# Strassen-like autoencoder kernel: negations at half steps, spread pass-0 sums, first blocks in halves, last block summed on chip

### Which function is being tuned?

```python
# B = 2048 rows, L = 2, D = 1024, F = 4096, all float32
f = relu(einsum('bld,ldf->bf', x, W_enc) + b_enc)
x_hat = einsum('bf,lfd->bld', f, W_dec) + b_dec
```

### What does the change do?

The points at which ScalarE negates loaded blocks are now numbered in half steps, and lie between two half roundings or after both; several move later by half a step to a step, and GpSimd's adding and keeping DMAs move with them. The copies that begin pass 0's sums in DRAM go out every second step instead of every step, with the blocks in another order. The first block of each operand is loaded as two halves, x's by SyncE and the weight's by ScalarE's queue. For the last product, the two output blocks under it are loaded onto the chip early, VectorE adds the PSUM banks to them tile by tile, and SyncE stores 256 KB pieces as they are made, in place of two adding DMAs of 1 MB.

```diff
--- before.py
+++ after.py
@@ -51,6 +51,8 @@
 
 OUTERS = len(PASSES) * len(OUTER)
 PRODUCTS = OUTERS * POSITIONS
+
+LAST_BLOCK = (OUTERS - 1, "12")
 AT = {"11": (0, 0), "12": (0, 1), "21": (1, 0), "22": (1, 1)}
 
 
@@ -146,9 +148,10 @@
 
 FIRST, TERMS_BEFORE, TERMS, KEPT, KEPT_BEFORE = counts()
 
-NEG_AT = {(0, "11"): (-1, 1), (1, "11"): (-1, 1), (1, "12"): (-1, 1), (0, "21"): (-1, 3),
-          (0, "12"): (-1, 4), (1, "22"): (-1, 4), (0, "22"): (-1, 5), (1, "21"): (-1, 5)}
-NEG_ORDER = sorted(((u + NEG_AT[side, b][0]) * POSITIONS + NEG_AT[side, b][1], list(NEG_AT).index((side, b)), u, side, b)
+
+NEG_AT = {(0, "11"): (-1, 2), (1, "11"): (-1, 3), (1, "12"): (-1, 4), (0, "21"): (-1, 6),
+          (0, "12"): (-1, 8), (1, "22"): (-1, 9), (0, "22"): (-1, 11), (1, "21"): (-1, 12)}
+NEG_ORDER = sorted(((u + NEG_AT[side, b][0]) * 2 * POSITIONS + NEG_AT[side, b][1], list(NEG_AT).index((side, b)), u, side, b)
                    for u in range(OUTERS) for side, b in NEG_AT if recipe(u, side)[1][1])
 NEG_COUNT = {(u, side, b): i + 1 for i, (_, _, u, side, b) in enumerate(NEG_ORDER)}
 
@@ -186,7 +189,7 @@
             for b in range(2):
                 stored_before[u, b, s] = stores[b, s]
                 adds[b, s] += 16 if kind == "enc" and o == O7 else 0
-            for how, b, c in outputs_of(u):
+            for how, b, c in outputs_of(u) if (u, s) != LAST_BLOCK else []:
                 plain, final = stores[b, s]
                 stores[b, s] = (plain, final + 16) if how == ONTO else (plain + 16, final)
                 if kind == "dec":
@@ -208,6 +211,8 @@
         (kind, half), o = what(u)
         for i, (how, b, c) in enumerate(outputs_of(u)):
             for s in SUBS:
+                if (u, s) == LAST_BLOCK:
+                    continue
                 evac = u * POSITIONS + LAST_PART[s] + 1
                 later = 2 + 2 * i if kind == "enc" and o == O7 else 1
                 at.setdefault(evac + later, []).append((u, how, b, c, s))
@@ -218,12 +223,12 @@
 FINISH_ORDER = [job for step in sorted(OUTPUT_AT) for job in OUTPUT_AT[step] if job[1] == FINISH]
 FINISHED = {(u, b, s): (i + 1) * NT for i, (u, how, b, c, s) in enumerate(FINISH_ORDER)}
 
-PRE_STEPS = {(0, 0): (1, 1), (1, 0): (1, 1), (1, 1): (7 * POSITIONS + 1, 1), (0, 2): (9 * POSITIONS, 3),
+PRE_STEPS = {(0, 0): (1, 2), (1, 0): (2, 2), (1, 1): (7 * POSITIONS + 1, 1), (0, 2): (9 * POSITIONS, 3),
              (1, 2): (9 * POSITIONS + 1, 3), (1, 3): (11 * POSITIONS, 3), (0, 3): (16 * POSITIONS, 3)}
 PRE_PASSES = [[0, 2, 3], [0, 1, 2, 3]]
 PRE_AT = {}
 for (side, p), (first, apart) in PRE_STEPS.items():
-    for i, b in enumerate(A_BLOCKS):
+    for i, b in enumerate(("11", "21" if side == 0 else "12", "12" if side == 0 else "22", "22" if side == 0 else "21")):
         PRE_AT.setdefault(first + i * apart, []).append((p, side, b))
 STEPS = PRODUCTS + 12
 
@@ -267,6 +272,7 @@
         pre_copied = [{b: sem(f"pre_copied{side}_{b}") for b in AT} for side in range(2)]
         pre_added = [{b: sem(f"pre_added{side}_{b}") for b in AT} for side in range(2)]
         biases_loaded = sem("biases_loaded")
+        first_half = [sem("a_first_half"), sem("w_first_half")]
         negated = sem("negated")
         a_summed = sem("a_summed")
         w_summed = sem("w_summed")
@@ -278,6 +284,9 @@
         act_evacs = sem("act_evacs")
         dve_evacs = sem("dve_evacs")
         finished = sem("finished")
+        tail_loaded = [sem(f"tail_loaded{i}") for i in range(2)]
+        tail_summed = sem("tail_summed")
+        tail_stored = sem("tail_stored")
 
         def slot(side, u, b):
             return raw[side][:, SLOT[side][u][b], :]
@@ -368,6 +377,11 @@
                 return source(u, 1, "R", b), ["B11", "B22"]
             return source(u, 0, "S1", b), ["A21", "A22"]
 
+        def tail(i):
+
+            side, name = ((0, "spare"), (1, "spare0"))[i]
+            return raw[side][:, SLOT[side][OUTERS - 1][name], :], outputs_of(OUTERS - 1)[i][2]
+
         block = ctx.enter_context(nc.Block())
 
         @block.sync
@@ -396,7 +410,9 @@
                 wait_source(sp, p * len(OUTER), side, terms[0], b)
                 sp.dma_start(to, source(p * len(OUTER), side, terms[0], b)).then_inc(pre_copied[side][b], 16)
 
-            for side, b in ((0, "11"), (1, "11"), (0, "12"), (1, "21"), (0, "21"), (1, "12"), (1, "22"), (0, "22")):
+            sp.dma_start(a_raw[:, 0, :HALF], xT[0, 0, 0, 0, :, :HALF]).then_inc(first_half[0], 16)
+            sp.dma_start(a_raw[:, 0, HALF:], xT[0, 0, 0, 0, :, HALF:]).then_inc(loaded[0][0], 16)
+            for side, b in ((0, "12"), (1, "21"), (0, "21"), (1, "12"), (1, "22"), (0, "22")):
                 load(0, side, b)
             for step in range(STEPS):
                 u, pos = divmod(step, POSITIONS)
@@ -426,6 +442,21 @@
                         store(*job)
                 for p, side, b in PRE_AT.get(step, []):
                     copy_pre(p, side, b)
+                if step == PRODUCTS - 5:
+                    sp.wait_ge(a_split, chunks(OUTERS - 2, 6))
+                    sp.wait_ge(w_split, chunks(OUTERS - 2, 6))
+                    for i in range(2):
+                        to, c = tail(i)
+                        (o, b), (_, s) = {"22": (O5, 1 - main_buffer(OUTERS - 1)), "21": (O4, main_buffer(OUTERS - 1))}[c], LAST_BLOCK
+                        wait_stored(sp, b, s, STORED[of_outer(OUTERS - 1, o), b, s])
+                        sp.dma_start(to, result(OUTERS - 1, c, s)).then_inc(tail_loaded[i], 16)
+            for n in range(NT):
+                for i in range(2):
+                    at, c = tail(i)
+                    cols = slice(n * N, (n + 1) * N)
+                    sp.wait_ge(tail_summed, 2 * n + i + 1)
+                    sp.dma_start(result(OUTERS - 1, c, LAST_BLOCK[1])[:, cols], at[:, cols]).then_inc(tail_stored, 16)
+            sp.wait_ge(tail_stored, 16 * NT * 2)
             for b in range(2):
                 for s in SUBS:
                     wait_stored(sp, b, s, STORED[OUTERS - 1, b, s])
@@ -491,24 +522,26 @@
                 if pos == 1:
                     add_term(v, 0, "11")
                     add_term(v, 1, "11")
+                if pos == 2:
                     add_term(v, 1, "12")
                 if pos == 3:
                     keep(v, 0, "11")
                     keep(v, 1, "11")
-                    keep(v, 1, "12")
                     add_term(v, 0, "21")
                 if pos == 4:
+                    keep(v, 1, "12")
                     add_term(v, 0, "12")
+                if pos == 5:
                     add_term(v, 1, "22")
-                if pos == 5:
                     keep(v, 0, "21")
                     add_term(v, 0, "22")
+                if pos == 6:
                     add_term(v, 1, "21")
-                if pos == 6:
                     keep(v, 0, "12")
                     keep(v, 1, "22")
                 if pos == 0 and u > 0:
                     keep(u, 0, "22")
+                if pos == 1 and u > 0:
                     keep(u, 1, "21")
                 q = step - 3
                 w, sub = q // POSITIONS, SUB_OF[q % POSITIONS]
@@ -539,10 +572,14 @@
                 cols = slice(c * HALF, (c + 1) * HALF)
                 if t >= RING:
                     act.wait_ge(tiles_done, tile_done(t - RING, NT - 1))
-                if c == 0:
+                if q == 0 and c == 0:
+                    act.wait_ge(first_half[0], 16)
+                elif c == 0 or q == 0:
                     wait_operand_a(u, pos)
                 act.activation(a_hi[:, r, :], slot(0, u, A_OF[pos])[:, cols], ACT.Copy).then_inc(a_hi_made, 1)
-                if c == 0:
+                if q == 0 and c == 0:
+                    act.wait_ge(first_half[1], 16)
+                elif c == 0 or q == 0:
                     wait_operand_w(u, pos)
                 act.activation(w_hi[:, r, :], slot(1, u, W_OF[pos])[:, cols], ACT.Copy).then_inc(w_hi_made, 1)
 
@@ -570,26 +607,33 @@
                     else:
                         act.activation(tile, tile, ACT.Identity, bias=b_dec_cols[:, at:at + 1]).then_inc(finished, 1)
 
+            def negations(at):
+                for when, _, u, side, b in NEG_ORDER:
+                    if when == at:
+                        negate(u, side, b)
+
             def negate(u, side, b):
                 act.wait_ge(loaded[side][SLOT[side][u][b]], FIRST[side, u, b])
                 act.activation(slot(side, u, b), slot(side, u, b), ACT.Copy, scale=-1.0).then_inc(negated, 1)
 
+            act.dma_start(w_raw[:, 0, :HALF], w_enc[0, 0, 0, 0, 0, :, :HALF]).then_inc(first_half[1], 16)
+            act.dma_start(w_raw[:, 0, HALF:], w_enc[0, 0, 0, 0, 0, :, HALF:]).then_inc(loaded[1][0], 16)
             act.dma_start(b_enc_cols[:, :], b_enc[:, :]).then_inc(biases_loaded, 16)
             act.dma_start(b_dec_cols[:, :], b_dec[:, :]).then_inc(biases_loaded, 16)
             for step in range(STEPS):
                 if step < PRODUCTS:
```

(17 more changed lines are left out.)

### What did one profiled run look like?

The page is one execution under the profiler, slowest core; times in us unless marked ns, Lnnn a source line. Parts: engine busy times, 40 slices in busy tenths (PEclk is TensorE's granted clock), DMA queues, the critical chain, the costliest instruction groups (busy, mean ns, idle before and its releaser), DMA issues.

```text
span 2193.1 us, 23155 instructions
## 1 busy us (share of the span) xinstructions
PE 2143.7 (98%) x9408; PEld 1770.4 (81%) x9408; DVE 1774.2 (81%) x1336; ACT 1140.4 (52%) x1125; POOL 173.0 (8%) x216
## 2 busy tenths in 40 slices
PE   8989999999999999999999999999999999999996
PEld 6867888888887888888888888888888887888875
DVE  7669889877868988897778789889867877988792
ACT  4456544565745544355575645566444554444542
POOL 0010000010100010000000110001000110000100
PEclk9999999999999999999999999999999999999998
DMA  9999665997998999586895998788784799579966
GB/s 350 306 298 346 165 204 160 312 304 240 294 303 273 353 275 284 179 262 211 238 316 166 327 341 241 230 248 232 229 242 139 230 306 273 162 184 249 242 140 118
DMA packets 72138, 546.80 MB, mean 249 GB/s; under 512 B 8608, under 2 KB 8608, under 8 KB 8608
## 3 DMA queue, kind: packets, MB, share of 16 engines
q0 software_dynamic: 30528, 222.31, 46.1%
q1 hardware_dynamic: 41216, 322.98, 37.4%
q10 hardware_dynamic: 288, 0.02, 0.0%
HBM read 406.87 MB, written 188.74 MB: 272 GB/s over the span
## 4 chain that ended last, share of the span: by engine, by line
PE 79%; DMA 8%; issue 6%; DVE 5%; ACT 1%; POOL 0%; SPq 0%; POOLq 0%; DVEq 0%; ACTq 0%
PE ps L711 26%; PE ps L713 26%; PE ps L712 26%; DMA w_raw<-w_enc 4%; DMA w_raw<-w_dec 2%; DVE w_lo L610 1%; DVE a_lo L602 1%; DMA a_raw<-f_raw 1%; DMA w_raw<-w_pre 1%; DVE quarter L679 1%; DVE a_raw L633 1%; ACT a_hi L544 0%; DVE a_raw L631 0%; POOL x_hat L473 0%; DVE w_raw L647 0%
## 5 line engine op out<-in xcount | busy, mean ns | idle before, releaser
L711 PE MATMUL ps<-a_hi,w_hi 128*128 128x512 f32 x3136 | 1224.5, 390 | 32.9 <-issue 21.1
L712 PE MATMUL ps<-a_lo,w_hi 128*128 128x512 f32 x3136 | 1223.1, 390 | 0.0
L713 PE MATMUL ps<-a_hi,w_lo 128*128 128x512 f32 x3136 | 1222.8, 390 | 0.0
L544 ACT ACTIVATE a_hi<-a_raw 128x1024 fp32r<-128x1024 f32 x392 | 414.3, 1057 | 690.2 <-PE ps L713 686.1
L602 DVE TENSOR_TENSOR a_lo<-a_raw,a_hi 128x1024 fp32r<-128x1024 f32 x392 | 477.9, 1219 | 350.6 <-ACT a_hi L544 350.3
L711 PEld LDWEIGHTS ps<-a_hi,w_hi 128*128 128x128 f32 x3136 | 590.4, 188 | 160.1 <-issue 37.4
L713 PEld LDWEIGHTS ps<-a_hi,w_lo 128*128 128x128 f32 x3136 | 590.5, 188 | 123.2
L712 PEld LDWEIGHTS ps<-a_lo,w_hi 128*128 128x128 f32 x3136 | 590.6, 188 | 122.4
L610 DVE TENSOR_TENSOR w_lo<-w_raw,w_hi 128x1024 fp32r<-128x1024 f32 x392 | 477.5, 1218 | 3.6 <-ACT w_hi L547 3.6
L547 ACT ACTIVATE w_hi<-w_raw 128x1024 fp32r<-128x1024 f32 x392 | 410.0, 1046 | 82.0 <-DVE w_raw L654 48.4
L679 DVE TENSOR_TENSOR quarter<-ps,quarter 128x1024 f32<-128x1024 f32 x328 | 389.4, 1217 | 37.4 <-PE ps L713 37.2
(11 more groups left out here) (24 smaller groups left out, 275.6 us busy)
## 6 DMA issues: line engine op xcount, KB each, us to landing
w_raw<-w_enc SPq DMA_DIRECT2D x48, 1024.0 KB, 13.4
w_raw<-w_dec SPq DMA_DIRECT2D x48, 1024.0 KB, 12.9
a_raw<-f_raw SPq DMA_DIRECT2D x40, 1024.0 KB, 7.2
a_raw<-xT SPq DMA_DIRECT2D x32, 1024.0 KB, 10.6
f_raw<-quarter SPq DMA_DIRECT2D x32, 1024.0 KB, 13.9
x_hat<-quarter POOLq DMA_DIRECT2D x32, 1024.0 KB, 13.1
a_raw<-x_sum SPq DMA_DIRECT2D x24, 1024.0 KB, 7.1
w_raw<-w_enc POOLq DMA_DIRECT2D x24, 1024.0 KB, 12.3
```

The source lines that it names most:

```text
L544: act.activation(a_hi[:, r, :], slot(0, u, A_OF[pos])[:, cols], ACT.Copy).then_inc(a_hi_made, 1)
L711: pe.matmul(bank, w_hi[:, r, w], a_hi[:, r, x], start=start, stop=False, skip_group_check=True)
L712: pe.matmul(bank, w_hi[:, r, w], a_lo[:, r, x], start=False, stop=False, skip_group_check=True)
L713: last = pe.matmul(bank, w_lo[:, r, w], a_hi[:, r, x], start=False, stop=stop, skip_group_check=True)
```

### What were the times without the change?

| | before |
|---|---|
| time, median of 3 runs | 2194.7 us (2191.84 to 2197.74) |
| profiled execution, its own time / span | 2194.95 us / 2193.1 us |
| TensorE busy | 2143.7 us, 98% of the span, 9408 matmuls, about 390 ns each |
| VectorE busy | 1774.2 us, 81% |
| ScalarE busy | 1140.4 us, 52% |
| granted TensorE clock, mean | 0.993 |
| `x_hat<-quarter` adding DMA, 1 MB, issue to landing | 13.1 us median |
| `w_raw<-w_enc` issued by GpSimd, 1 MB, issue to landing | 12.3 us median |
| loads into `w_raw`, issue to landing | 6.1 to 37.1 us, median 12.6 us |
| DMA share, 0 to 200 us | 0.89 to 1.02 |

### Did it help?

Change in run time: +0.59%.

The changed kernel is slower: 2210.25 us median (2207.97 to 2215.02, 7 runs) against 2197.74 us (2191.84 to 2205.22, 7 runs), a ratio of 1.0059 with a 95% interval of 1.0041 to 1.0078.

What follows compares the result with a forecast made beforehand. The prediction took TensorE to bound the kernel, busy 2143.7 of 2193.1 us. Gains of 9.5 us at the end, 2 us at the start and 7 us in the middle summed to 18.5 us, thus 2176 us, range 2163 to 2187 us.

Steps and rivals of the forecast that it cites:

- What bounds the kernel: Whole span: TensorE bounds the kernel, busy for 2143.7 of 2193.1 us, leaving at most some 49 us idle.
- The end: After the last matmul: the stretch to the span's end falls from 16.5 to 7 us, 9.5 us gained.
- The start: First loads and roundings: with halves on two queues, TensorE starts about 2 us earlier than 10.74 us.
- The middle: TensorE's nine waits, 21.1 us together: later negations gain 7 us of all these places, part returning as a later wait.
- the strongest way to the other side: Weight block 21's later negation: its addition lands late in 16 outer steps, 24 us lost, 2200 us; slower overall 0.04.
- the gain near 120 us: TensorE's longest wait, 8.9 us: moving negations half a step or a step, 5.5 or 11 us, covers most of it.

### Why was the prediction wrong?

The prediction was 2176 us (2163 to 2187), faster; the kernel took 2210.25 us, 0.6% slower than before. The main cause is one of the five negations that were moved later, that of weight block 21 (second row, first column of the four blocks of a weight operand). The block is negated a step later, the DMA that adds its second term is issued a step later, and its store to DRAM comes a step later; in passes 1 to 3 the sum then lands after ScalarE needs it. With that block's schedule alone put back, and all the rest of the change left in, the kernel took 2188.28 us: 22 us less than the changed kernel, and 10 us less than the kernel before. The traces of the two lie 25.9 us apart: 11.5 us are waits of TensorE after 200 us, 9.6 us waits before that, and 4.6 us slower clock. The first of these is the late block. The waits of the first 200 us are another matter, told below, and the edit also swapped the order of two additions, which may count there.

**What bounds the kernel: right.** TensorE was busy for 97 to 98% of the span, and what moved were its waits, its clock and the end.

**The end: right in mechanism, too large.** I expected 16.5 us after the last matmul to become 7; they became 10.1 us, a gain of 6.4 us and not 9.5. The sums did end 1.3 us after the last matmul. What I left out is that eight small stores are issued by one engine, one after the other, at up to 1.7 us each: the last was issued 4.7 us after the last matmul and landed 5.0 us later. With only this and the halves left of the change, the kernel took 5.5 us less than before.

**The start: wrong, worth nothing instead of 2 us.** TensorE began at 10.69 us in place of 10.74. I took it that a half block lands in less time than a whole one. But four halves were in flight on two queues at once, and the first half of x was ready at 7.10 us, later than the whole block before (5.72 us). Between 2 and 8 us the DMA engines moved 277 GB/s in place of 363. The second queue and the smaller pieces came together, so which of them cost this is open. The Trainium skill, in "DMA: Bandwidth & Descriptors", section "Issuing engines are not separate DMA queues", says that transfers started by different engines run on the same 16 DMA engines and interleave; the trace agrees in so far as two queues brought the halves no sooner.

**The middle: the step that failed.** I expected 7 us less of waiting; the traces show 21.4 us more, and 5.1 us for the slower clock. Two terms were wrong.

The first is the cost of the later addition onto weight block 21. I had named it as the strongest way to the other side and gave 4% to the kernel being slower at all. I priced that DMA by its median, 12.3 us, against a margin of 16 us before ScalarE needs the block, and so put nothing for it into the sum. In pass 1 the margin was 12.5 us (issued at 788.39 us, needed at 800.9 us) and the landing took 32.6 us, with the DMA engines busy throughout (share 1.03). ScalarE stood for 20.2 us and TensorE for 12.8 us. In the kernel before, the same addition had some 22 us and took 18.2 us. In passes 2 and 3 the margins were 10.5 and 13.0 us and the landings 23.0 and 26.6 us. I had thought of 1.5 us in each of 16 outer steps; the trace has three long waits of TensorE, one in each of passes 1 to 3 (12.8, 5.2 and 5.7 us). The kernel before already showed the range in which a transfer onto these tiles can fall, 6.1 to 37.1 us; the upper end, not the median, was the number to set beside the margin.

The second is the gain near 120 us. The wait of 8.9 us there did go, but nothing was won by it. I had expected part of it to return as a later wait; in the changed kernel 18.5 us of waits stand between 180 and 200 us. In all six kernels that had the moved negations, the spread of pass 0's sums or both, the early wait shrank to under 2 us and 7 to 19 us of waits came between 180 and 200 us; the two without either kept the early wait and had none between 180 and 200 us. So the moved negations are not needed to remove that wait, as I had reasoned: the spread does it too.

**What I hadn't seen: the block's store.** Its copy to DRAM moved by a step as well, and VectorE may not overwrite the block until the copy has landed. With the negation and the addition put back but not the store, VectorE waited 5.2 and 7.3 us for it, and the kernel took 2203.27 us, 15 us more than with the store put back too.

**The rival cause, the spread of pass 0's sums,** is not the main one: with it undone alone the kernel took 2208.12 us, and the kernel before with nothing but the moved negations took 2216.44 us, 18.3 us more than before. It does shape the first 200 us. In pass 0 the changed kernel waits 14.8 us for a copy of an x block to DRAM and 3.7 us for weight block 21. The copy's wait was 4.2 us with the spread undone, 8.3 us with the moved negations alone, 9.1 us with the spread but the negations at their old places, 6.1 us with weight block 21 put back in full, and absent with both undone. The wait for the weight block stood there with all negations undone too (6.4 us of TensorE, 24.6 us of ScalarE). How much of these waits is the spread's, how much the moved negations' and how much the order of the additions' remains open.

### What carries over to other kernels?

When a step of a chain of transfers is moved later to free one engine's queue, set the time left until its first reader, and the time left until its slot is overwritten, beside the slowest landing in a stretch of the same DMA load, not beside the median. Try such moves block by block: putting back one block out of five took the kernel from 12.5 us above the kernel before to 10 us below it. Whether the other four moves pay is not shown. With them the kernel took 2188.28 us and with all negations undone 2195.81 us, but the difference lies in the first 200 us, where these two kernels differ in the order of two additions as well. And count the issues of a tail that is cut in pieces, since one queue starts them one by one.

### What did the hardware show that I had not expected?

- The same kind of transfer, 1 MB added onto a block in SBUF by GpSimd's queue, took a median of 13.0 us over the changed kernel and 32.6 us at 788 us, with two adding DMAs from DRAM to DRAM issued by the same engine in the 11 us before it. The very same addition took 18.2 us in the kernel before, at a DMA share of 1.01 against 1.03.
- Half a block (512 KB) was ready later, at 7.10 us, than a whole one (1 MB) at 5.72 us, when other halves were started on a second queue at the same moment.
- SyncE's issues of 256 KB stores took 0.34 to 1.69 us each when eight followed one another.
- The length of a wait alone did not decide whether the clock fell: with weight block 21 put back in full, a wait of 2.4 us of TensorE was followed by a matmul of 0.77 us, and one of 3.9 us by a matmul of 0.47 us.
